# Softmax stage of a graph network kernel: the step on a macro's sums, the merge and the table rows three macros behind the masks instead of two

### What is the reference?

```python
z = h @ W_fc.T
a = z_src @ blk[0] + z_dst @ blk[K] + ex @ w_e        # + terms of the moments: one constant c
att = jnp.where(a > 0, a, SLOPE * a)
m = jax.ops.segment_max(att, dst, num_segments=N)
expv = jnp.exp(att - m[dst])
denom = jax.ops.segment_sum(expv, dst, num_segments=N)
w = expv / denom[dst]
msg = w[:, None] * (z_src + ez)
return jax.ops.segment_sum(msg, dst, num_segments=N)
```

### What does the change do?

Everything that handles the sums of a macro moves one step later against the masks: on VectorE window_sums, new_maxima and merge take m-3 in step m; on ScalarE factors takes m-3; SyncE's update_rows takes m-4, and load_t waits for one store fewer. ScalarE's exps now waits until the sums of m-2 are done, since they read the buffer that it writes. The loop ends are changed to match: three merges follow the last step instead of two.

```diff
--- before.py
+++ after.py
@@ -534,8 +534,8 @@
                 m = it * U + q
                 if not isinstance(m, int) or m >= 2:
                     sp.wait_ge(f_mask, m - 1)
-                if not isinstance(m, int) or m >= 4:
-                    sp.wait_ge(f_tabs, m * 16 - 48)
+                if not isinstance(m, int) or m >= 5:
+                    sp.wait_ge(f_tabs, m * 16 - 64)
                 sp.sem_inc(s_held[1], 1)
                 sp.dma_start(f_t[:, q % 2, :], t_dram[0:1, bass.ds(row, W)].to_broadcast([P, W])
                              ).then_inc(f_trow[q % 2], 16)
@@ -549,17 +549,17 @@
                 rows = rows_of(0, U)
                 for q in range(U):
                     load_t(0, q, rows[q])
-                    if q >= 3:
-                        update_rows(0, q - 3, rows[q - 3])
+                    if q >= 4:
+                        update_rows(0, q - 4, rows[q - 4])
                 with sp.Fori(1, NM // U) as it:
-                    rows = rows_of(it * U - 3, U + 3)
+                    rows = rows_of(it * U - 4, U + 4)
                     for q in range(U):
-                        load_t(it, q, rows[q + 3])
-                        update_rows(it, q - 3, rows[q])
-                rows = rows_of(NM - 3, 3)
-                for q in range(3):
-                    sp.wait_ge(f_tabs, 16 * (NM + q - 3))
-                    update_rows(NM // U, q - 3, rows[q])
+                        load_t(it, q, rows[q + 4])
+                        update_rows(it, q - 4, rows[q])
+                rows = rows_of(NM - 4, 4)
+                for q in range(4):
+                    sp.wait_ge(f_tabs, 16 * (NM + q - 4))
+                    update_rows(NM // U, q - 4, rows[q])
                 sp.wait_ge(f_tabs, 16 * NM)
                 sp.sem_inc(s_held[1], 1)
             with sp.If(far == 1):
@@ -855,13 +855,16 @@
                 a_.activation(f_fact[0:W, :], f_ratio[0:W, :], ACT.Exp).then_inc(f_resc, 1)
 
             def exps(it, q):
-                act.wait_ge(f_sub, it * U + q + 1)
+                m = it * U + q
+                act.wait_ge(f_sub, m + 1)
+                if not isinstance(m, int) or m >= 2:
+                    act.wait_ge(s_zfree, m + SL - 1)
                 a_.activation(f_probs[:, q % 2, :, :], f_scores[:, q % 2, :, :], ACT.Exp).then_inc(f_exp, 1)
 
             def act_step(it, q, first=False):
                 add_s(it, q)
-                if not first or q >= 2:
-                    factors(it, q - 2)
+                if not first or q >= 3:
+                    factors(it, q - 3)
                 if not first or q >= 1:
                     exps(it, q - 1)
 
@@ -871,9 +874,9 @@
                 with act.Fori(1, NM // U) as it:
                     for q in range(U):
                         act_step(it, q)
-                factors(NM // U, -2)
                 exps(NM // U, -1)
-                factors(NM // U, -1)
+                for q in (-3, -2, -1):
+                    factors(NM // U, q)
             with act.If(far == 1):
                 with act.Fori(0, NM) as m:
                     c0 = act.snap(act.value_load(cum_i[0:1, bass.ds(m, 1)], min_val=0, max_val=NM * NB))
@@ -1818,12 +1821,12 @@
                 masks(it, q)
                 if not first or q >= 1:
                     less_maxima(it, q - 1)
-                if not first or q >= 2:
-                    window_sums(it, q - 2)
+                if not first or q >= 3:
+                    window_sums(it, q - 3)
                 scores_top(it, q)
-                if not first or q >= 2:
-                    new_maxima(it, q - 2)
-                    merge(it, q - 2)
+                if not first or q >= 3:
+                    new_maxima(it, q - 3)
+                    merge(it, q - 3)
                 segment_maxima(it, q)
 
             with dve.If(far == 0):
@@ -1833,10 +1836,11 @@
                     for q in range(U):
                         dve_step(it, q)
                 last = NM // U
-                less_maxima(last, -1)
-                for q in (-2, -1):
+                for q in (-3, -2, -1):
                     dve.wait_ge(f_tabn, NM + q)
                     window_sums(last, q)
+                    if q == -3:
+                        less_maxima(last, -1)
                     new_maxima(last, q)
                     merge(last, q)
             with dve.If(far == 1):
```

### What does the profiler show before the change?

One profiled execution on the slowest core, in us unless ns is written; L12 is line 12 of the kernel. 1 busy time (PEld: TensorE's weight loads), 2 busy tenths in 40 slices (PEclk: granted clock), 3 DMA queues, 4 the chain that ended last, 5 costly groups with the idle time before them and its releaser, 6 DMA issues.

```text
span 5410.3 us, 58300 instructions
## 1 busy us (share of the span) xinstructions
PE 2201.0 (41%) x12305; PEld 1788.2 (33%) x12306; DVE 2997.5 (55%) x9197; ACT 2238.6 (41%) x9095; POOL 3003.6 (56%) x3151
## 2 busy tenths in 40 slices
PE   3445444545454555555786322222222222222222
PEld 1333333433444344444676321122211221122111
DVE  8555444544454555555664455555555555556556
ACT  2566666666555555543163222222222222222222
POOL 6656565565545555544513366666666666666662
PEclk8665555665555565555588655555555555555555
DMA  7443222232232233332331111221212221112112
GB/s 217 115 112 81 71 64 61 68 70 64 67 71 67 65 67 70 69 67 66 85 71 35 17 30 31 29 30 30 30 29 29 30 31 29 29 30 30 30 30 64
DMA packets 726918, 308.39 MB, mean 57 GB/s; under 512 B 661869, under 2 KB 662029, under 8 KB 726480
## 3 DMA queue, kind: packets, MB, share of 16 engines
q1 hardware_dynamic: 612608, 160.26, 15.0%
q0 software_dynamic: 100032, 105.80, 9.4%
q10 hardware_dynamic: 13968, 39.17, 2.1%
HBM read 206.21 MB, written 98.73 MB: 56 GB/s over the span
## 4 chain that ended last, share of the span: by engine, by line
another core or an unknown queue 26%; issue 25%; DVE 25%; ACT 12%; PE 9%; DVEq 2%; DMA 0%; POOL 0%; ACTq 0%; SPq 0%; POOLq 0%
DVE work L1373 4%; PE half_banks L995 3%; ACT ohp L728 3%; DVE oh_all L1286 3%; ACT ohj L730 3%; ACT z_sb L712 3%; DVE work L1789 2%; DVE work L1781 2%; ACT half_banks L847 2%; DVE zg L1386 1%; DVEq L1362 1%; PE half_banks L1163 1%; PE half_banks L1013 1%; DVE tab L1807 1%
## 5 line engine op out<-in xcount | busy, mean ns | idle before, releaser
L620 POOL DMA_INDIRECT sorted_dram<-ea_sb,idx x1563 | 1516.1, 970 | 1198.3 <-ACT ea_sb L720 711.1
L648 POOL DMA_INDIRECT zg<-z_dram,idx x1563 | 1479.8, 947 | 964.3 <-issue 898.5
L995 PE MATMUL half_banks<-z_sb,zg 128*128 128x65 f32 x4280 | 889.5, 380 | 870.7 <-DVE work L1373 621.5
L995 PEld LDWEIGHTS half_banks<-z_sb,zg 128*128 128x128 f32 x4280 | 855.8, 294 | 1014.2 <-DVE zg L1386 807.9
L1373 DVE TENSOR_TENSOR work<-work,half_banks 128x65 f32 x2140 | 463.9, 217 | 1016.3 <-remote 815.4
L1174 PE MATMUL low_banks<-ident,f_top 128*80 128x128 f32 x196 | 85.3, 435 | 1521.2 <-DVE f_top L1792 1473.0
L728 ACT ACTIVATE ohp<-trow,zg 128x128 bf16<-128x128 f32 x1568 | 478.5, 386 | 405.4 <-remote 333.2
L712 ACT ACTIVATE z_sb<-z_sb 128x98 f32<-128x98 f32 x1560 | 420.9, 271 | 481.5 <-issue 261.4
L847 ACT ACTIVATE half_banks<-half_banks,f_s 128x80 f32<-128x80 f32 x1568 | 357.5, 316 | 617.9 <-issue 459.4
L1174 PEld LDWEIGHTS low_banks<-ident,f_top 128*80 128x80 f32 x196 | 27.9, 142 | 1559.2 <-DVE f_top L1792 1509.1
L730 ACT ACTIVATE ohj<-trow,zg 128x98 bf16<-128x98 f32 x1568 | 460.7, 363 | 122.1 <-issue 119.8
(11 more groups left out here) (304 smaller groups left out, 3434.8 us busy)
## 6 DMA issues: line engine op xcount, KB each, us to landing
z_sb<-sorted_dram SPq DMA_DIRECT2D x592, 132.0 KB
ea_sb<-in_edge_attr_dram SPq DMA_DIRECT2D x195, 256.0 KB
sorted_dram<-ea_sb,idx POOLq DMA_INDIRECT x1563
zg<-z_dram,idx POOLq DMA_INDIRECT x1563
sorted_dram<-big_b ACTq DMA_DIRECT2D x4, 3333.0 KB
sorted_dram<-big_b ACTq DMA_DIRECT2D x4, 3069.0 KB
f_t<-t_dram SPq DMA_DIRECT2D x196, 40.0 KB
sorted_dram<-big_b ACTq DMA_DIRECT2D x4, 1353.0 KB, 11.2
```

Of the source, the lines that this page charges most:

```text
L620: g_.indirect_dma_start(out=sorted_dram[BUF[c]][:, :], out_offset=bass.IndirectOffsetOnAxis(ap=idx[0:n, m % 4, g:g + 1], axis=0), in_=ea_s ...
L648: g_.indirect_dma_start(out=zg[0:n, s, g, 0:ZW + 1], out_offset=None, in_=z_dram[:, :], in_offset=bass.IndirectOffsetOnAxis(ap=idx[0:n, s, ...
L995: ins = t_.matmul(banks[4 + n % 2][:, u * AW:(u + 1) * AW], oh_step[:, n % 2, u, :], es_sb[:, n % 4, u, 0:AW], start=True, stop=True)
```

### What were the times without the change?

| | us |
|---|---|
| median of 3 runs | 5421.55 |
| lowest and highest run | 5408.07, 5435.78 |
| the profiled execution, its time | 5412.1 |
| its span, first to last instruction | 5410.3 |
| busy in it: TensorE, VectorE, ScalarE, GpSimd | 2201.0, 2997.5, 2238.6, 3003.6 |
| mean granted TensorE clock | 0.562 |

### What happened to the run time?

Faster: a run takes 1.0% less time than it did.

The kernel after takes 5363.54 us (median; 5357.15 to 5370.54), beside 5424.54 us (5408.07 to 5435.78) for the kernel before on the same chip: a ratio of 0.990, with a 95% interval of 0.9864 to 0.9936. 61 us are gone. The forecast was 5362 us. The profiled execution is the slowest of those after, 5370.54 us with a span of 5368.7 us; against the profiled execution of before (5412.1 us) it is 41.6 us shorter. The softmax stage gives 56 of that: from GpSimd's first gather to the end of the span it is 2430 us (2938.42 to 5368.7) in place of 2486 (2923.92 to 5410.3). What lies ahead of the stage isn't touched by the change and took 14.5 us longer in this execution.

The account below looks back on a forecast made before the run. No engine is full: gathers hold TensorE's sums while GpSimd's full ring waits for them. 188 x (12.01 - 11.6) = -77, +20 long gaps, +4 end: about -53 us from 5412.1, 5359, with offset 5362 us; 8-in-10 range 5150 to 5440.

Parts of the forecast that it names:

- The hold and its loop: Softmax stage: gather runs delay TensorE's sums while GpSimd's full ring waits for those sums; this loop makes 12.1 us a macro.
- L1800's wait goes, 1.2 us appear at the scores: VectorE's 4.57 us wait at the sums' first read goes; some 1.2 us of wait for ScalarE's copy appear at L1789.
- A new wait at the reduction, 5 to 7 us every second step: Sign to look for: VectorE newly waits 5 to 7 us at the maxima's reduction L1814 in every second step.
- Start after a release: TensorE's next sums start about 1.2 us after held sums are released, instead of 4.7 us in the old order.
- Held length after the last gather: Held sums end 3.46 us after a run's last gather begins, plus 0.4 allowed; two macros (a pair) take 23.0 to 23.4 us.
- Sum for the stage: Softmax stage: 188 macros at 11.6 instead of 12.01 us give -77 us; long gaps add 20.
- The long gaps: GpSimd's second gather comes 1.30 us late some 20 times; in a pair of macros each costs 1 us: +20 (0 to 20).
- The end: Loop end: three merges instead of two add at most 7.89 us, less 3.6: +4 us (0 to +8).
- Waits taken as hidden: ScalarE's exps wait costs 0; the table's 7.89 us round trip stays hidden under the 8.58 us step by 0.7 us.
- the hold does not matter: Rival, 9%: short sums pass beside gathers, so GpSimd alone sets 10.04 us a macro: 5066 us.
- all sums are held: Rival, 12%, slower: TensorE held from the first gathers after a pause, 13.0 to 13.3 us a macro: 5600 to 5660 us.
- the wait only moves: Rival, 20%: L1800's wait becomes one at L1814, pairs cost 24 us, 12.0 us a macro: 5394 to 5449 us.

Follow-up runs that it names:

- e1: Kernel after with one gather in place of eight a macro from the eighth macro on; 4843.85 us beside 5418.83 us for the kernel before.
- e2: Kernel before with one gather in place of eight a macro from the eighth macro on; 4854.80 us beside 5418.83 us for the unedited kernel before.
- e3: Kernel after with four gathers in place of eight a macro from the eighth macro on; 4857.80 us beside 5418.83 us for the kernel before.
- e5: Kernel after with gathers, but for the first seven macros, fetching 24 bytes a row in place of 264; 5407.01 us beside 5459.57 us for before.
- e11: Kernel after with four products instead of eight in a macro's sums (half the sum left out), gathers unchanged; 5331.92 us, 84 us under before.
- e4: Kernel after with a one-column fill of a spare tile on GpSimd behind every gather; 5365.33 us beside 5418.83 us for before.
- e9: Kernel after with a GpSimd fill of 768 bf16 columns behind each macro's eighth gather, three areas in turn; 5353.61 us beside 5415.75 us for before.
- e10: Kernel after with GpSimd fills of 384 bf16 columns behind each macro's fourth and eighth gather; 5344.98 us beside 5415.75 us for before.
- e6: Kernel after with a 128-column fill of a spare tile on GpSimd behind every gather; 5380.44 us beside 5459.57 us for before.

### Why was the prediction right?

*The hold and its loop.* That runs of gathers delay the sums, and that the delay, not a full engine, sets 12 us, is shown by e1 to e3, and by e5 that it isn't the bytes: with the hold gone a usual macro takes 8.87 us. For a step without held sums 8.58 us was forecast; the two steps shown take 8.77 and 8.86.

*A wrong reading of the rows.* I said that the usual sums begin in between the free ones of 3079.60 and the late ones of 3088.18. They don't: the usual sums of 4002.31 begin 0.18 us into the fourth gather of their run, as those of 3079.60 do. In the trace 131 sums of the kernel before begin in the fourth gather and are counted 6.9 to 7.4 us later, so the free ones of 3079.60, near the stage's start, are the exception. The forecast stands on the sums begun with a run's first gather, and these do pass: 2.3 to 2.7 us in the eleven cases of the kernel after whose count the trace has.

*L1800's wait goes, 1.2 us appear at the scores.* L1803 waits nowhere; L1792 waits 251.8 us in 183 places, 1.38 us each.

*A new wait at the reduction, 5 to 7 us every second step.* 406.0 us in 83 places, 4.9 on average, 6.8 at most, 5.54 in the step shown: right in place and frequency, a touch shorter than said.

*Start after a release.* I had 1.2 us. The release shows 0.74 us ahead of the gather of 3300.69, so at 3299.95, and the sums start at 3300.70: 0.75 us. The 0.43 us that I had put for the turn L1174 behind the release is what is missing: the turn's count arrives 0.03 us behind that of the sums, so it costs nothing there. *Held length after the last gather.* I had 3.46 and 0.4 more; it is 3.9 us (3.62 to 4.02 in the 81 long waits). The two together give the pair: 15 x 1.255 + 3.90 + 0.74 = 23.46, forecast 23.0 to 23.4, measured 23.36 in the pair shown. GpSimd runs 16 gathers between all of its 85 long pauses from 3200 to 5200 us, where before had 128 runs of 8 and 18 of 16. The pauses are 4.6 us from start to start, not 3.3: I had given the pause of the old order to the new one, though the held length of 3.46 to 3.86 that I used in the sum asks for 4.2 to 4.6. That slip touched only the sign to look for.

*Sum for the stage.* Forecast 188 x 0.41 - 20 = 57 us; measured 188 x 0.31 = 58, or 53 without the first and last macros. The forecast of 5362 us and the median of 5363.54 lie 1.5 us apart; that closeness is luck, as the four runs spread over 13 us, and the pace of the pairs, the long gaps and the end each missed by several microseconds, not all the same way. The long gaps were counted too dear in one way and rightly in the whole: 9 second gathers come 2.0 to 2.4 us after the first from 3200 to 5200 us, where before has 18, so half of them fell into the pauses, some 10 us rather than 20, and the pace without them was 0.04 us less good than taken (11.69 less 10 / 188, against 11.6).

*The end.* The last three merges:

```profile
5329.15 0.28 DVE L1810 SCALAR_TENSOR_TENSOR tab<-half_banks,f_fact,tab 80x66 f32<-80x66 f32 x1
...
5335.68 0.28 DVE L1810 SCALAR_TENSOR_TENSOR tab<-half_banks,f_fact,tab 80x66 f32<-80x66 f32 x1
...
5340.42 0.28 DVE L1810 SCALAR_TENSOR_TENSOR tab<-half_banks,f_fact,tab 80x66 f32<-80x66 f32 x1
```

6.53 and 4.74 us apart, where before had one distance of 7.89. The third merge thus adds 3.4 us to that distance; I had 7.89 less 3.6 and took 4. From the last gather to the end of the span the kernel after needs 83.1 us (5285.57 to 5368.7) and before 84.7 (5325.54 to 5410.3), so the whole end got no longer.

*Waits taken as hidden.* ScalarE's `exps` (L862) does not appear among ScalarE's waits of the stage: 0, as taken. The table's round trip was not always hidden: L1771 waits 28.1 us for it in ten places, up to 3.2 us. I had put it under every 8.58 us step with 0.7 us to spare. Those waits stand ahead of the reduction in VectorE's queue and are mostly in the shadow of the held sums.

*The rivals.* That the hold does not matter (5066 us, with the rule of the Trainium skill, "SBUF — State Buffer", section "Who interferes with whom", that TensorE never waits on anyone) fell: it is 13.8 us from the sums of 3286.20 to the release, against 2.34 in e1 and e3. Whether TensorE itself waits is less clear than the prediction has it: its instructions start on time in the trace, and what is seen to come late is the count. The same section of the Trainium skill says that DMA never contends with a compute engine. As far as bytes go the trace of e5 agrees: 9 GB/s in place of 31, and the pace stayed. That all sums are held (slower, 5600) fell too: the sums of 3300.70, started with the first gather of a run, let the turn behind them pass, and VectorE's reduction of 3308.85 has no wait. That the wait only moves (12.0 us a macro) came nearest in mechanism; it took a pair of 24 us, and it was 23.4.

*What was too narrow.* The prediction says that gathers hold TensorE's products up. Shown is that the count of the finished sums comes late, together with the count of the turn behind them; that the products themselves stand still isn't shown. And the hold isn't TensorE's alone: SyncE is slowed in the same stretches in both orders, and e11 shows VectorE held. Apart from the 0.43 us above this changed no number, as in both orders it was TensorE's count for which the others waited.

### What carries over to other kernels?

A wait named in the profile is worth only what is late next: 746.5 us of waiting for the sums brought 61 us, because the delay behind them stayed and the next turn in TensorE's queue passed it on. Before work is moved behind a wait, compare how long the thing waited for takes when alone (2.43 us here) with how long it is until its end is told (7.4 us, and not the 2.32 of its record), and look for what runs beside it. If that is a long run of a neighbour's indirect transfers, their number is worth more than any order around them (four in place of eight: over 500 us, of which at most some 310 can be the hold's); that longer rows in fewer gathers would do it too is argued from e5, where bytes cost nothing, and wasn't tried.

### What did the runs show of the hardware?

GpSimd's indirect gathers of 128 rows, 1.25 us apart, hold other engines once a run has gone on for some gathers (in the kernel before, sums begun in the third gather of a run are counted after 2.3 to 6.6 us, in 18 cases, and those begun in the fourth after 6.9 to 7.4, in 131): 16 products that are counted as done after 2.34 us alone were counted after 7.4 us before and 13.8 us after, 2.6 to 3.9 us after the last gather of the run has started. The turn behind them is counted 0.03 us later, though it takes 0.45 us alone, so what is held is at least in part the word and not the work. Single turns of TensorE inside a run pass (L1179 at 3286.01, in the run that ends at 3296.05). It doesn't depend on the bytes (24 or 264 a row), nor on what memory the products read, and stops of 0.3 to 0.7 us between batches leave most runs of 16 (e4, e9, e10); runs of four with 5.0 us from start to start are free of it. It can catch VectorE too, in steps that wait only for VectorE itself (up to 6.2 us in e11), and it slows SyncE: a transfer's start that takes 0.33 us in e1 takes 0.7 us, and 311 of SyncE's 961 register and wait instructions from 3200 to 4700 us last 0.6 to 0.8 us in the kernel after, none of over 1200 in e1, e2 or e3. What it is that is occupied meanwhile stays open: the traces show no engine, no queue and no transfer that is full, with a DMA share of 0.20, and 0.12 in e5.

The fills showed a smaller thing: GpSimd can put 0.11 us of work behind each gather for nothing, as the usual 0.30 us between two gathers shrinks to 0.19 (e4), and 0.22 us lengthen the distance only from 1.25 to 1.34 us (e6).
